# Expert outputs added to token sums in memory by accumulating indirect transfers

**Profile.** The page is one execution under the profiler, slowest core; times in us unless marked ns, Lnnn a source line. Parts: engine busy times, 40 slices in busy tenths (PEclk is TensorE's granted clock), DMA queues, the critical chain, the costliest instruction groups (busy, mean ns, idle before and its releaser), DMA issues.

```text
span 1444.7 us, 18526 instructions
## 1 busy us (share of the span) xinstructions
PE 1071.2 (74%) x5660; PEld 657.1 (45%) x5660; DVE 784.6 (54%) x1284; ACT 471.2 (33%) x717; POOL 417.0 (29%) x249
## 2 busy tenths in 40 slices
PE   1978766666658886599999979999879712887830
PEld 1545633333334453245555645555576511555520
DVE  4395489999983366255541254130545551566633
ACT  1434056666651202154430032123212101444510
POOL 2462044343440000244420064130000243243433
PEclk9998968888778998799999989999989755899975
DMA  4300000000002000821110001010000026677545
GB/s 133 107 30 22 23 0 1 1 0 1 1 1 87 22 0 0 305 66 44 47 56 5 0 1 59 30 59 0 29 1 1 30 74 165 176 216 227 178 113 154
DMA packets 62154, 89.01 MB, mean 62 GB/s; under 512 B 9905, under 2 KB 30005, under 8 KB 61967
## 3 DMA queue, kind: packets, MB, share of 16 engines
q1 hardware_dynamic: 53132, 77.92, 17.3%
q0 software_dynamic: 8960, 10.29, 2.7%
HBM read 56.90 MB, written 31.25 MB: 61 GB/s over the span
## 4 chain that ended last, share of the span: by engine, by line
PE 53%; DVE 16%; issue 13%; ACT 7%; DMA 5%; POOL 3%; DVEq 1%; ACTq 0%; SPq 0%; POOLq 0%
PE PS L954 33%; PE PS L1105 6%; PE PS L1078 5%; DVE ONEHOT_S L1504 3%; DMA GATHER<-slots_out,GIDX 2%; PE PS L1235 2%; PE PS L1128 2%; POOL slots_in L641 2%; DMA STG<-in_L_mix_WkT_dram 2%; DVE XET L1802 1%; ACT AWAY L767 1%; ACT W L900 1%; ACT ONEHOT_S L770 1%; DVE QW L1402 1%; ACT XET L913 1%
## 5 line engine op out<-in xcount | busy, mean ns | idle before, releaser
L1078 PE MATMUL PS<-ONEHOT_S,ONEHOT_D 128*128 128x314 f16 x720 | 150.9, 369 | 87.1 <-DVE ONEHOT_S L1504 70.4
L954 PE MATMUL PS<-XT,GU 128*128 128x416 f16 (+1 forms) x792 | 145.6, 343 | 13.9 <-POOL WD L592 13.9
L1078 PEld LDWEIGHTS PS<-ONEHOT_S,ONEHOT_D 128*128 128x128 f16 x720 | 75.6, 116 | 161.1 <-issue 65.8
L954 PE MATMUL PS<-W,XT 128*125 128x512 f16 x600 | 138.9, 392 | 7.7 <-DVE XN L1568 4.7
L1504 DVE TENSOR_SCALAR ONEHOT_S<-IOTA_S,SRC,SRCV 128x626 f16<-128x626 f16 x280 | 140.4, 561 | 0.2 <-PE PS L1078 0.2
L954 PEld LDWEIGHTS PS<-XT,GU 128*128 128x128 f16 x792 | 77.7, 98 | 86.8 <-issue 28.4
L954 PEld LDWEIGHTS PS<-W,XT 128*125 (+1 forms) x600 | 84.7, 142 | 60.7 <-issue 16.7
L571 POOL TENSOR_TENSOR ACCI<-ACCI,LH 125x1256 int32<-125x1256 int32 x20 | 64.6, 3228 | 135.1 <-DVE LH L1488 135.1
L630 POOL TENSOR_TENSOR W<-STG,W 128x2048 f16<-128x2048 f32 x16 | 65.3, 4083 | 113.9 <-ACT W L900 113.9
L586 POOL TENSOR_TENSOR QUANT<-TERN,QUANT 128x1536 f32<-128x1536 f16 x11 | 34.4, 3125 | 209.3 <-DVE TERN L1557 209.3
L1105 PE MATMUL PS<-AT,XK 125*128 125x416 f16 (+1 forms) x480 | 87.2, 344 | 4.2 <-issue 4.2
(11 more groups left out here) (270 smaller groups left out, 1753.6 us busy)
## 6 DMA issues: line engine op xcount, KB each, us to landing
STG<-in_L_ffn_w_dram SPq DMA_DIRECT2D x32, 512.0 KB, 4.6
slots_in<-ZERO SPq DMA_DIRECT2D x1, 9984.0 KB, 29.8
XE<-slots_in SPq DMA_DIRECT2D x16, 624.0 KB
slots_out<-EO SPq DMA_DIRECT2D x16, 624.0 KB
STG<-in_L_mix_w_qkv_dram SPq DMA_DIRECT2D x3, 1024.0 KB, 5.2
counts_low_kept<-AT SPq DMA_DIRECT2D x1, 3051.8 KB
STG<-in_L_ffn_w_gateT_dram SPq DMA_DIRECT2D x11, 256.0 KB, 3.0
STG<-in_L_ffn_w_upT_dram SPq DMA_DIRECT2D x11, 256.0 KB, 3.4
```

Of the source, the lines that this page charges most:

```text
L954: last = te.matmul(dst, a, b, start=(n == 0), stop=(n == len(pairs) - 1))
L1078: last = te.matmul(PS[:, ds((before + i) % 2 * 2 + (4 + h), 1), 0:HW].rearrange("p a c -> p (a c)"), ONEHOT_D[:, j // BATCH, j % BATCH, :] ...
```

**Starting point.**

| | before |
|---|---|
| median of 3 runs (1444.25 to 1447.76) | 1447.54 us |
| span of the profiled execution | 1444.7 us |
| busy: TensorE, VectorE, ScalarE, GpSimd | 1071.2, 784.6, 471.2, 417.0 us |
| mean memory traffic over the span | 62 GB/s |
| mean granted TensorE clock | 0.876 |

**Task.**

```python
dispatch, combine, loss = top2_gating(x, w_gating)    # gates g1, g2 of each token, scaled so that g1 + g2 = 1
expert_inputs = jnp.einsum('bnd,bnec->ebcd', x, dispatch)
hidden = jax.nn.relu(jnp.einsum('ebcd,edh->ebch', expert_inputs, w1))
expert_outputs = jnp.einsum('ebch,ehd->ebcd', hidden, w2)
output = jnp.einsum('ebcd,bnec->bnd', expert_outputs, combine)
...
x = x + _L1_ffn_ref(_layernorm(x, axis=-1)[None], ...)[0]
```

**Change tried.** The scattered rows become 528 elements long: 16 more follow the 512 of the token, of which the first holds the token's number and the second its gate for this choice. The rows of the second choice are written over those of the first, so they wait for the first ten scatters. `X` is stored to a table `sums` in memory. For each expert VectorE reads the token numbers and gates out of the loaded rows (`rows_of`), the evacuations multiply by the gate, and GpSimd adds the three blocks of 104 rows to `sums` by accumulating indirect transfers; those of an expert wait until those of the expert before have landed. Unused slots point at 312 spare rows of `sums`. At the end one transfer copies `sums` to the output. The gathers, `slots_out` and its stores, and the final VectorE additions go.

```diff
+ROW = D + 16
...
-        ZERO = at("ZERO", [128, 512], F32, "STG", 1536 * 4)
-        XET = at("XET", [128, 2, 2, KT, CAP], F16, "XK")
-        XE = at("XE", [CT, 2, 3, D], F32, "MT")
+        XNR = at("XNR", [TP, NT, ROW], F32, "XN")
+        ZERO = at("ZERO", [128, ROW], F32, "AT", 46560)
+        XET = at("XET", [128, 2, 2, KT, CAP], F16, "XK", 640)
+        XE = at("XE", [CT, 2, 3, ROW], F32, "MT")
+        TOKEN = at("TOKEN", [TP, NT], F32, "AT", 22272)
+        EMPTY = at("EMPTY", [CT, 3], F32, "AT", 22336)
+        SIDE = at("SIDE", [CT, 4, 3], F32, "AT", 22368)
+        AIDX = at("AIDX", [CT, 4, 3], I32, "AT", 22432)
         HTMP = at("HTMP", [128, 2, 2 * CAP], F32, "AT")
         HH = at("HH", [128, 2, 2, 2, CAP], F16, "AT", 4992)
         EO = at("EO", [CT, 2, 3, D], F32, "AT", 9984)
-        GATHER = at("GATHER", [TP, 4, D], F32, "AT", 22272)
...
-        slots_in = nc.dram_tensor("slots_in", [SLOTS + 2 * N, D], F32).ap()
-        slots_out = nc.dram_tensor("slots_out", [SLOTS, D], F32).ap()
+        slots_in = nc.dram_tensor("slots_in", [SLOTS + 2 * N, ROW], F32).ap()
+        sums = nc.dram_tensor("sums", [N + CAP, D], F32).ap()
...
                 if n == 3:
                     sp.wait_ge(zero_made, 1)
                     sp.dma_start(slots_in[0:SLOTS, :].rearrange("(p r) d -> p r d", p=128),
-                                 ZERO[:, :].unsqueeze(1).to_broadcast([128, SLOTS // 128, D])).then_inc(zero_stored, 16)
-            sp.wait_ge(zero_stored, 16)
+                                 ZERO[:, :].unsqueeze(1).to_broadcast([128, SLOTS // 128, ROW])).then_inc(zero_stored, 16)
+                    sp.dma_start(sums[N:N + CAP, :].rearrange("(p r) d -> p r d", r=3),
+                                 ZERO[0:CT, 0:D].unsqueeze(1).to_broadcast([CT, 3, D])).then_inc(zero_stored, 16)
+            sp.wait_ge(zero_stored, 32)
...
             def load_slots(e, par):
                 if not peeled(e, 2):
                     bk.filled(sp, "slots_T", 2, e - 2)
+                    sp.wait_ge(row_numbers, e * 2 - 2)
                 sp.dma_start(XE[:, par, :, :], slots_in[ds(e * CAP, CAP), :].rearrange("(c p) d -> p c d", p=CT))\
                     .then_inc(slots_loaded[par], 16)
 
-            def store_slots(e, par):
-                bk.emptied(sp, "expert", 7, e)
-                sp.dma_start(slots_out[ds(e * CAP, CAP), :].rearrange("(c p) d -> p c d", p=CT), EO[:, par, :, :])\
-                    .then_inc(outs_stored[par], 16)
-
             for e in range(3):
                 load_expert(e, e % 2)
+            sp.wait_ge(xn_ready, 4 * NT)
+            sp.dma_start(sums[0:N, :].rearrange("(t p) d -> p t d", p=TP), X[:, :, :]).then_inc(sums_begun, 16)
             sp.wait_ge(scattered, 16 * 2 * NT)
             for par in range(2):
                 load_slots(par, par)
@@ -482,14 +484,12 @@
                 for par in range(2):
                     load_slots(i * 2 + (par + 3), 1 - par)
                     load_expert(i * 2 + (par + 4), par)
-                    store_slots(i * 2 + par, par)
             load_slots(NE - 1, 1)
-            for e in range(NE - 4, NE):
-                store_slots(e, e % 2)
-            for i in range(NT):
-                sp.wait_ge(y_ready, i + 1)
-                sp.dma_start(out[i * TP:(i + 1) * TP, :], X[:, i, :]).then_inc(stored, 16)
-            sp.wait_ge(stored, 16 * NT)
+            for par in range(2):
+                sp.wait_ge(outs_added[par], 48 * (NE // 2))
+            sp.dma_start(out.rearrange("n d -> (n d)").rearrange("(a b) -> a b", a=128),
+                         sums[0:N, :].rearrange("n d -> (n d)").rearrange("(a b) -> a b", a=128)).then_inc(stored, 16)
+            sp.wait_ge(stored, 16)
...
+            bk.after_products(pool, "agg0")
+            pool.wait_ge(counts_spilled, 16)
             g.memset(ZERO[:, :], 0.0).then_inc(zero_made, 1)
...
+            g.iota(TOKEN[:, :], [[TP, NT]], base=-N, channel_multiplier=1, allow_small_or_imprecise_dtypes=True).then_inc(route_consts, 1)
+            g.iota(EMPTY[:, :], [[CT, 3]], base=N, channel_multiplier=1, allow_small_or_imprecise_dtypes=True).then_inc(route_consts, 1)
+            g.memset(XNR[:, :, D:ROW], 0.0).then_inc(route_consts, 1)
...
-            pool.wait_ge(zero_stored, 16)
+            pool.wait_ge(zero_stored, 32)
             for c in range(2):
                 pool.wait_ge(places_ready, c + 1)
                 for i in range(NT):
                     g.indirect_dma_start(out=slots_in, out_offset=bass.IndirectOffsetOnAxis(ap=SIDX[:, c, i:i + 1], axis=0),
-                                         in_=XN[:, i, :], in_offset=None).then_inc(scattered, 16)
-            for e in range(2, NE):
-                expert_low(e)
-
-            pool.wait_ge(gather_rows, 2)
-            for u in range(2):
-                pool.wait_ge(outs_stored[u], 16 * (NE // 2))
-            for n in range(2 * NT):
-                if n >= 4:
-                    pool.wait_ge(half_added if n % 2 == 0 else y_ready, (n - 4) // 2 + 1)
-                g.indirect_dma_start(out=GATHER[:, n % 4, :], out_offset=None, in_=slots_out,
-                                     in_offset=bass.IndirectOffsetOnAxis(ap=GIDX[:, n % 2, n // 2:n // 2 + 1], axis=0))\
-                 .then_inc(gathered[n % 4], 16)
+                                         in_=XNR[:, i, :], in_offset=None).then_inc(scattered, 16)
+            expert_low(2)
+
+            def add_outs(e, par):
+                bk.emptied(pool, "expert", 5, e)
+                bk.emptied(pool, "expert", 7, e)
+                if e:
+                    pool.wait_ge(outs_added[1 - par], 48 * ((e + 1) // 2))
+                for c in range(3):
+                    g.indirect_dma_start(out=sums, out_offset=bass.IndirectOffsetOnAxis(ap=AIDX[:, e % 4, c:c + 1], axis=0),
+                                         in_=EO[:, par, c, :], in_offset=None, compute_op=ALU.add).then_inc(outs_added[par], 16)
+
+            pool.wait_ge(sums_begun, 16)
+            for e in range(NE):
+                add_outs(e, e % 2)
+                if e + 3 < NE:
+                    expert_low(e + 3)
...
             def first_out(e, par):
                 bk.filled(act, "expert", 5, e)
+                act.wait_ge(row_numbers, 2 * e + 2)
                 if e >= 2:
-                    act.wait_ge(outs_stored[par], 16 * (e // 2))
-                s.activation(EO[:, par, 0, :], B[5][:CT, :], ACT.Copy, scale=UNSCALE).then_inc(bank_free[5], 1)
+                    act.wait_ge(outs_added[par], 48 * (e // 2))
+                s.activation(EO[:, par, 0, :], B[5][:CT, :], ACT.Identity, scale=SIDE[:, e % 4, 0:1]).then_inc(bank_free[5], 1)
...
-            normed_T("ln3_T", 3 * NT)
+            normed_T("ln3_T", 3 * NT, XNR)
...
-            norm("ln3_T", 3, add_products("proj", 0))
+            norm("ln3_T", 3, add_products("proj", 0), XNR[:, :, 0:D])
...
-            dve.wait_ge(route_consts, 3)
+            dve.wait_ge(route_consts, 6)
             own.mark(v.memset(CARRY[:, 0, :], 0.0))
+            own.step(v.tensor_reduce(K[2], R[0], AX.X, ALU.max))
 
             for c in range(2):
-                own.step(v.tensor_reduce(K[2 + c], R[c], AX.X, ALU.max))
                 own.step(v.tensor_tensor(R[2], R[c], by_expert(K[2 + c]), ALU.is_equal))
                 own.step(v.tensor_tensor(R[2], R[2], by_tokens(EBASE[:, 1, :]), ALU.mult))
                 own.step(v.tensor_reduce(K[4], R[2], AX.X, ALU.max))
@@ -1757,6 +1767,13 @@
                 if c == 0:
                     own.step(v.tensor_tensor(R[2], R[0], R[3], ALU.mult))
                     own.step(v.tensor_tensor(R[1], R[0], R[2], ALU.subtract))
+                    own.step(v.tensor_reduce(K[3], R[1], AX.X, ALU.max))
+                    own.step(v.tensor_tensor(K[4], K[2], K[3], ALU.add))
+                    own.step(v.tensor_scalar(K[4], K[4], 1e-9, None, ALU.add))
+                    own.step(v.reciprocal(K[4], K[4]))
+                    for a in range(2):
+                        m = own.mark(v.scalar_tensor_tensor(K[7 + a], K[2 + a], UNSCALE, K[4], ALU.mult, ALU.mult))
+                    own.after(m)
...
-                v.tensor_copy(SIDX[:, c, :], K[9]).then_inc(places_ready, 1)
-                own.step(v.tensor_tensor(K[8], K[6], K[10 + c], ALU.mult))
-                v.tensor_copy(GIDX[:, c, :], K[8]).then_inc(gather_rows, 1)
-
-            own.step(v.tensor_tensor(K[4], K[2], K[3], ALU.add))
-            own.step(v.tensor_scalar(K[4], K[4], 1e-9, None, ALU.add))
-            own.step(v.reciprocal(K[4], K[4]))
-            for c in range(2):
-                own.step(v.tensor_tensor(K[2 + c], K[2 + c], K[4], ALU.mult))
-                own.step(v.tensor_tensor(K[2 + c], K[2 + c], K[10 + c], ALU.mult))
+                own.mark(v.tensor_copy(SIDX[:, c, :], K[9]))
+                if c:
+                    dve.wait_ge(scattered, 16 * NT)
```

(37 more changed lines are left out.)

**Forecast.** The prediction took sixteen 12 us links of additions waiting for landings as the bound: first output at 1246, links to 1438, copy to 1451, plus 2.8 us to a median of about 1454. It forecast 1453 us, range 1422 to 1490.

**After the run.** New time over old: 1.0135, so slower.

| | before | after |
|---|---|---|
| median of 4 runs | 1447.65 us | 1466.22 us (1462.04 to 1470.37) |
| ratio after to before, 95% interval | | 1.0135 (1.0111 to 1.0158) |
| span of the profiled execution | 1444.7 us | 1460.3 us |
| start of the last evacuation of the first expert | 1238.5 us | 1247.2 us |
| the same of the sixteenth expert | 1387.0 us | 1431.4 us |

The account below looks back on a forecast made before the run.

Parts of the forecast that it names:

- the chain of landings: Expert loop: each expert's additions wait until the previous expert's have landed; sixteen links of 12 us, 192 us in all.
- the sum: Span after the change: first output at 1246, sixteen links to 1438, copy to 1451, median at about 1454 us.
- an adding transfer takes 9 us to land: Expert additions: it also reads its target, among transfers taking 0.72 of the engines; plain ones land in 5.6 or 6.7 us.
- VectorE and ScalarE wait for free output buffers: Expert loop: both engines wait for output buffers, since a 12 us link is longer than 9.9 us per expert.
- GpSimd's 24 busy us of 63: Expert loop before the change: GpSimd was said to be busy for only 24 of 63 us.
- the first output comes 7 us later: Before the experts: waiting between scatter halves, 6.1 less 1.5 us, plus small VectorE operations delays the first output to 1246.
- the copy takes 13 us: At the end: one transfer copies the 2.56 MB of sums to the output at about 300 GB/s, some 13 us.
- The rival: Expert loop: adding transfers land in 6.7 us, the 9.7 us link hides, about 1426 us; chance of faster 0.38.

**Why the direction was right and the reason was not.**

The main cause: the additions were put into GpSimd's queue ahead of the low part of the weights of a later expert. The low part reads SBUF for 4.1 to 4.7 us, and so late it falls on VectorE's own work; VectorE stands until it ends, and GpSimd's next issues wait for VectorE. This ring set the pace of the changed kernel, whose sixteen experts took 184.2 us instead of 148.5. With the low part issued before the additions they took 172.2 us. With memsets of equal length in its place, which read nothing (and leave the low parts of the weights of experts 3 to 15 out), they took 163.5 in one run, and VectorE's subtraction of the hidden layer's high part (`HH`) 0.81 us at every expert instead of up to 6.0. The sums of VectorE's time agree: before, its subtractions took 43.2 us, 30.2 more than sixteen of 0.81; after, the same subtractions, the scalings of the weights and the copies of three gates together took 52.5 us more than they take unheld (43.9, 23.5 and 15.9 us, less 16 of 0.81, 13 of 1.21 and 13 of 0.16), 22.3 us more than before. With the low part first the same sum is about 38 us, and with the chain of landings taken away as well about 30, as before. The hold need not be the whole: with the memsets `HH` is never held, and the loop was still 15.0 us longer than before, while TensorE waited 32 us for weights that came late from the same queue.

The prediction was slower, 1453 us, between 1422 and 1490; measured were 1466.22 us. That it came out slower and inside the range is luck: the chain that made it slower in the sum did not set the pace, and a ring that the sum does not have was about as long. Point by point:

- That an adding transfer takes 9 us to land, and that a chain of sixteen links of 12 us (two issue intervals of 1.5 us and a landing) sets the pace: this step failed. An adding transfer landed in 5.3 us on the median, and at the last experts, where links stand alone, one took 10.0 and 10.7 us (two issue intervals of 1.9 us, a landing of 5.4 or 6.1, and 0.75 us to the next issue). With the chain taken away by a second table the loop took 188.2 us, no less. The first expert's additions to the copy at the end did take 12.6 us per expert, close to the 12 of the sum, but by another mechanism.
- That VectorE and ScalarE wait for free output buffers: they did so for 7.4 us in all, at the end. VectorE was held by GpSimd's reads instead. The prediction had taken GpSimd's 24 busy us of 63 for room and had not looked at what its other work would collide with once it was moved.
- The chain was real as a second limit: with the low part first, evacuations waited for landings at nearly every expert and an expert took 11.5 us; taking the chain away as well, by a second table, brought the loop to 161.6 us and the kernel to 0.9932 of the one before. That kernel leaves out the adding of the second table to the output, so what a whole one would gain is not shown.
- That the first output comes 7 us later: it was 8.7 us. The wait between the halves of the scatters was 6.6 us, as read from the landing before (6.1); the last landing took 9.3.
- That the copy takes 13 us: it took 9.8 us from issue to landing. The whole end after the last expert is 28.8 us shorter, and that is why the slower loop cost only 15.6 us of the span.
- The rival, that adding transfers land like plain ones and the time is about 1426 us, had its condition come true and its time not: it too left GpSimd's queue out. The time fell below that before in two kernels only, and both leave something out: 1434.49 us with the low part first and the second table, whose two tables are not added up, and 1439.4 us in one run with the memsets.

The Trainium skill, on the page SBUF — State Buffer, section "Who interferes with whom", says that a VectorE instruction with two inputs in SBUF contends with a GpSimd instruction that reads SBUF, and not with one that only writes it. The runs agree: VectorE's subtraction took 5.88 us beside the low part, 0.81 us beside the memsets. The page DMA: Bandwidth & Descriptors of the Trainium skill, section "Rules for kernel authors", says that an accumulating transfer reads its target and writes it later, and that another write in between is lost, which is what the waits between experts guard against; no run here shows a lost addition.

What stays open: the delay of the low part alone, put into the kernel before by memsets of scratch, cost 11.4 us in one run and not 35.7. The changed kernel has more on the same ring: evacuations of 1.40 us instead of 1.27, two small operations of which the copy is held too, and TensorE at a granted clock of 0.87 in most of the loop where the kernel before had 1.00, so that a product of 24 matmuls took 4.7 to 5.0 us there where it takes 3.3 at the upper clock of 2.4 GHz, and `HH` came later. TensorE had stood 3.0 to 4.3 us ahead of each of these products, where it stood 2.3 us before. Over all sixteen experts these products took 74.6 us instead of 64.1. These shares were not told apart.

**What to carry to other kernels.**

An engine that is idle most of the time still has an order: before work is put into its queue, look at which instruction behind it becomes late, and at what that one will then collide with. Where a change brings two waits of about equal length, taking away the hidden one alone shows nothing (188.2 against 184.2 us); take away the visible one first, then both. When work that others wait for and work with slack share a queue, put the first one ahead: here that edit of two lines gave back 12.7 of the 15.6 us of the profiled spans, and brought the ratio to the kernel before from 1.0135 to 1.003.

**What the runs showed of the hardware.**

- Issuing an adding indirect transfer of 104 rows took GpSimd 1.59 us, a plain one of 125 rows 1.19; landing took 5.3 and 6.0 us on the median. With the low part first the adding ones landed in 6.7 us, with the second table as well in 7.3.
- VectorE and GpSimd hold each other in both directions. In the kernel with the low part first, an issue took 3.04 us while VectorE scaled a tile from SBUF to SBUF, and 1.59 just after (timeline):

```profile
1328.90 3.04 POOL L656 DMA_INDIRECT sums<-EO,AIDX  x1 [0.30 <-issue]
1329.26 1.22 DVE L1702 TENSOR_SCALAR STG<-STG 128x2048 f32<-128x2048 f32 x1
...
1332.24 1.59 POOL L656 DMA_INDIRECT sums<-EO,AIDX  x1 [0.30 <-issue]
```

- A VectorE subtraction that by the records had begun 0.54 us before GpSimd's, and needs 0.81 us, stood until GpSimd's had ended. Having begun first did not protect it.
- One transfer of 2.56 MB within memory landed in 9.8 us.
